# Two intermediates of a graph layer computed in place in their PSUM banks instead of in SBUF tiles

## What was changed

The SBUF tile v and the view h (over w_raw) are gone. `combine` writes v back over the sums in the PSUM bank that it reads, and `v_high` and `v_low` read it there. `hidden` writes H back into its bank, and `residual` and `last_residual` read it there. A bank is thus free for the next graph's `apply_1` only once its residual is done, and TensorE waits for `y_done` where it waited for `h_done`. `apply_2` into banks 2 and 3 waits for all of v. On VectorE the first residual is moved ahead of the last `hidden`, and one wait for `t_summed` goes.

```diff
-        v = sb("v", [P, NB, D])
-        h = w_raw[:, :, :, :].rearrange("p k h c -> p (k h c)")[:, 0:NB * D].rearrange("p (b d) -> p b d", b=NB)
...
 def apply_1(g4, u, b, sources=range(NB), bank=None):
-                        pe.wait_ge(h_done, done(g4, b - 3))
+                        pe.wait_ge(y_done, done(g4, b - 3))
...
 def apply_2(g4, u, b, sources=range(NB)):
-                pe.wait_ge(v_ready, done(g4, max(sources) + 1))
+                pe.wait_ge(v_ready, done(g4, max(sources) + 1 if is_last(g4) or b < 2 else NB))
...
             for sources in (ALL[:2], ALL[2:]):
-                for b in ALL[:3]:
+                for b in ALL[:2]:
                     apply_2(ONE, 0, b, sources)
+            apply_2(ONE, 0, 2)
...
             for b in ALL[:3]:
-                pe.wait_ge(h_done, done(ONE, b + 1))
+                pe.wait_ge(y_done, done(ONE, b + 1))
                 apply_2(LAST4, 1, b, ALL[:2])
...
-            pe.wait_ge(h_done, done(ONE, 4))
+            pe.wait_ge(y_done, done(ONE, 4))
...
-            def v_high(g4, u, half):
+            def v_high(g4, u, half, banks=None):
-                nc.scalar.activation(v_hi_of(g4)[:, rows, :], v[:, rows, :], ACT.Copy).then_inc(vh_ready, 2)
+                banks = ps_u[:, rows, :] if banks is None else banks
+                nc.scalar.activation(v_hi_of(g4)[:, rows, :], banks[:, :, 0:D], ACT.Copy).then_inc(vh_ready, 2)
...
 def combine(g4, u, half, banks=None):
-                    nc.vector.scalar_tensor_tensor(v[:, b, :], banks[:, b % 2, 0:D], rcp[u][:, b:b + 1],
+                    nc.vector.scalar_tensor_tensor(banks[:, b % 2, 0:D], banks[:, b % 2, 0:D], rcp[u][:, b:b + 1],
                                                    c_one[u][:, b, 0:D], ALU.mult, ALU.add).then_inc(v_done, 1)
...
-            def v_low(g4, u, half):
+            def v_low(g4, u, half, banks=None):
-                nc.vector.tensor_tensor(v_lo_of(g4)[:, rows, :], v[:, rows, :],
+                banks = ps_u[:, rows, :] if banks is None else banks
+                nc.vector.tensor_tensor(v_lo_of(g4)[:, rows, :], banks[:, :, 0:D],
                                         v_hi_of(g4)[:, rows, :].bitcast(F32), ALU.subtract).then_inc(v_ready, 2)
...
 def hidden(g4, u, b):
-                nc.vector.scalar_tensor_tensor(h[:, b, :].rearrange("p (h d) -> p h d", h=2),
-                                               ps_u[:, b, 0:D].rearrange("p (h d) -> p h d", h=2), rcp[u][:, b:b + 1],
-                                               g0_of(g4, u)[:, b, :, 0:HD], ALU.mult, ALU.add).then_inc(h_done, 1)
+                rows = ps_u[:, b, 0:D].rearrange("p (h d) -> p h d", h=2)
+                nc.vector.scalar_tensor_tensor(rows, rows, rcp[u][:, b:b + 1], g0_of(g4, u)[:, b, :, 0:HD], ALU.mult,
+                                               ALU.add).then_inc(h_done, 1)
...
 def residual(g4, b):
-                nc.vector.scalar_tensor_tensor(y_of(g4)[:, b, :], h[:, b, :], 0.0, x_in_of(g4)[:, b, :], ALU.max,
+                nc.vector.scalar_tensor_tensor(y_of(g4)[:, b, :], ps_u[:, b, 0:D], 0.0, x_in_of(g4)[:, b, :], ALU.max,
                                                ALU.add, accum_out=y_sum[:, b:b + 1]).then_inc(y_done, 1)
...
             times_adj(4, 1, 1)
-            dve.wait_ge(t_summed, 4)
             hidden(0, 0, 0)
...
 def step(g4, u):              # VectorE
                 alpha_low(g4 + 4, 1 - u, 1)
+                hidden(g4, u, 1)
+                hidden(g4, u, 2)
+                residual(g4, 0)
+                hidden(g4, u, 3)
                 for b in range(1, NB):
-                    hidden(g4, u, b)
-                for b in range(NB):
                     residual(g4, b)
...
             alpha_low(ONE, 0, 1)
-            for b in range(2, NB):
-                hidden(TWO, 1, b)
-            for b in range(NB):
+            hidden(TWO, 1, 2)
+            residual(TWO, 0)
+            hidden(TWO, 1, 3)
+            for b in range(1, NB):
                 residual(TWO, b)
```

More of the change, by code:

```diff
@@ L1096, in _ @@
             finish(LAST // PAR - 1, TWO, 1)
-            v_high(LAST4, 1, 0)
+            v_high(LAST4, 1, 0, ps_b)
             deviations(ONE, 0)
-            v_high(LAST4, 1, 1)
+            v_high(LAST4, 1, 1, ps_a)
             normalise(ONE, 0)
@@ L1405, in _ @@
             residual(ONE, 2)
-            v_low(LAST4, 1, 0)
+            v_low(LAST4, 1, 0, ps_b)
             row_sums(LAST4, 1, 1, ps_a)
@@ L1411, in _ @@
             residual(ONE, 3)
-            v_low(LAST4, 1, 1)
+            v_low(LAST4, 1, 1, ps_a)
             def last_residual(b):
                 dve.wait_ge(h_done, done(LAST4, b + 1))
-                nc.vector.scalar_tensor_tensor(y_last[:, b, :], h[:, b, :], 0.0, x_last[:, b, :], ALU.max, ALU.add)\
+                nc.vector.scalar_tensor_tensor(y_last[:, b, :], ps_u[:, b, 0:D], 0.0, x_last[:, b, :], ALU.max, ALU.add)\
                     .then_inc(last_y, 1)
```

## What the kernel has to compute

```python
Xw = X @ Wv + bv
e = leaky_relu(sj[:, None, :] + si[:, :, None] + ab[0], negative_slope=0.2)   # sj, si: Xw @ halves of aw
alpha_matrix = A * exp(e)
transition = alpha_matrix / (sum(alpha_matrix, axis=-1, keepdims=True) + 1e-12)
H, Xk = 0, X
for k in range(3):
    H = H + Xk @ Wk[k] + bk[k]
    Xk = einsum('bij,bjd->bid', transition, Xk)
x = layernorm(x + relu(H))
```

## The kernel as it stood

| | before |
|---|---|
| device time, median of 3 (lowest to highest) | 353.68 us (353.66 to 353.71) |
| the profiled execution's own time, and its span | 352.45 us, 350.7 us |
| TensorE busy | 322.7 us, 92% |
| VectorE busy | 309.3 us, 88% |
| ScalarE busy | 253.8 us, 72% |
| GpSimd busy | 257.0 us, 73% |
| TensorE idle, waiting for v_lo | 16.4 us in 11 waits, longest 2.4 |
| TensorE idle, waiting for al_lo | 2.8 us in 2 waits |
| VectorE idle, waiting for TensorE before denom | 13.3 us in 13 waits |
| v_lo in the chain that ended last | 10% of the span |
| granted TensorE clock, mean | 0.992 |

### Profiler output for the unedited kernel

How to read it: one execution, slowest core, us unless ns; L and a number is a source line. 1 busy time by engine, 2 the same in 40 slices (tenths; PEclk the granted TensorE clock), 3 DMA queues, 4 the chain that set the end, 5 groups by cost and what they waited for, 6 DMA issues and landing times.

```text
span 350.7 us, 7386 instructions
## 1 busy us (share of the span) xinstructions
PE 322.7 (92%) x2270; PEld 310.3 (88%) x2270; DVE 309.3 (88%) x584; ACT 253.8 (72%) x532; POOL 257.0 (73%) x314
## 2 busy tenths in 40 slices
PE   8988899989989989899898989989899899999991
PEld 8876898989979979799897979979799899999991
DVE  2797987988999899998989989899998989997964
ACT  3658557668787778778787786778778869587753
POOL 1849589989797997979799797997979492812223
PEclk9999999989999999999999999999999999999998
DMA  7635042262352415334262543315335250623013
GB/s 262 279 120 151 3 179 93 77 232 83 140 193 102 170 61 212 120 120 161 75 228 75 171 158 120 150 60 210 120 126 187 109 178 15 233 104 133 3 61 120
DMA packets 13773, 47.25 MB, mean 135 GB/s; under 512 B 1839, under 2 KB 3637, under 8 KB 11701
## 3 DMA queue, kind: packets, MB, share of 16 engines
q1 hardware_dynamic: 11029, 38.84, 31.8%
q10 hardware_dynamic: 2720, 8.13, 6.0%
HBM read 38.54 MB, written 8.42 MB: 134 GB/s over the span
## 4 chain that ended last, share of the span: by engine, by line
PE 74%; DVE 17%; ACT 3%; issue 2%; POOL 2%; DMA 1%; POOLq 0%; DVEq 0%; ACTq 0%
DVE v_lo L1207 10%; PE ps_u L675 9%; PE ps_u L691 8%; PE ps_u L679 8%; PE ps_u L677 8%; PE ps_u L692 7%; PE ps_u L693 7%; PE ps_a L591 3%; PE ps_a L592 3%; PE ps_a L593 3%; PE ps_b L591 3%; PE ps_b L593 3%; PE ps_b L592 3%; DVE c_one L1151 2%; DVE alpha L1174 2%
## 5 line engine op out<-in xcount | busy, mean ns | idle before, releaser
L691 PE MATMUL ps_u<-v_hi,al_hi 128*128 128x256 f32 x240 | 68.9, 287 | 16.4 <-DVE v_lo L1207 16.4
L675 PE MATMUL ps_u<-g_hi,al_hi 128*128 128x258 f32 x240 | 70.0, 292 | 3.2 <-DVE al_lo L1180 2.8
L679 PE MATMUL ps_u<-g_hi,al_lo 128*128 128x258 f32 x240 | 68.2, 284 | 0.0
L677 PE MATMUL ps_u<-g_lo,al_hi 128*128 128x256 f32 x240 | 68.2, 284 | 0.0
L692 PE MATMUL ps_u<-v_lo,al_hi 128*128 128x256 f32 x240 | 67.7, 282 | 0.0
L693 PE MATMUL ps_u<-v_hi,al_lo 128*128 128x256 f32 x240 | 67.5, 281 | 0.0
L691 PEld LDWEIGHTS ps_u<-v_hi,al_hi 128*128 128x128 f32 x240 | 45.2, 188 | 20.7 <-DVE v_lo L1207 20.7
L1174 DVE SCALAR_TENSOR_TENSOR alpha<-alpha,factors,adj_in 128x512 f32<-128x512 f32 x64 | 56.5, 922 | 3.7 <-ACT alpha L919 3.7
L927 ACT ACTIVATE al_hi<-alpha 128x1024 fp32r<-128x1024 f32 x32 | 33.9, 1063 | 28.3 <-DVE alpha L1174 18.3
L675 PEld LDWEIGHTS ps_u<-g_hi,al_hi 128*128 128x128 f32 x240 | 46.0, 192 | 5.3 <-issue 2.4
L1229 DVE SCALAR_TENSOR_TENSOR y<-w_raw,x_in 128x256 f32<-128x256 f32 x60 | 49.4, 870 | 0.9 <-ACT res L951 0.8
(11 more groups left out here) (190 smaller groups left out, 923.8 us busy)
## 6 DMA issues: line engine op xcount, KB each, us to landing
adj_in<-adjT_dram SPq DMA_DIRECT2D x16, 1024.0 KB, 4.9
x_in<-x_dram SPq DMA_DIRECT2D x15, 512.0 KB, 3.3
xT_raw<-xT_dram SPq DMA_DIRECT2D x14, 512.0 KB, 3.2
out_dram<-res ACTq DMA_DIRECT2D x14, 512.0 KB, 4.3
si_wide<-si_row SPq DMA_DIRECT2D x15, 256.0 KB, 3.5
w_raw<-Wk_dram SPq DMA_DIRECT2D x2, 256.0 KB, 3.5
s_raw<-xT_dram SPq DMA_DIRECT2D x1, 512.0 KB, 4.8
xT_raw<-x_dram SPq DMA_DIRECT2D x1, 512.0 KB, 4.1
```

The lines of the kernel that those rows point to most:

```text
L675: nc.tensor.matmul(bank[:, 0:U1], al_hi[u][:, j, cols], g2_hi[u][:, j, :], start=j == 0, stop=False)
L677: nc.tensor.matmul(bank[:, 0:D], al_hi[u][:, j, cols], g2_lo[u][:, j, :], start=False, stop=False)
L679: end = nc.tensor.matmul(bank[:, 0:U1], al_lo[u][:, j, cols], g2_hi[u][:, j, :], start=False, stop=j == NB - 1)
L691: nc.tensor.matmul(bank, al_hi[u][:, j, cols], v_hi[:, j, :], start=j == 0, stop=False)
```

## Expected

Two chains, TensorE's and VectorE's, were taken to nearly tie in steady steps of about 21 us; +9.6 us for the new wait less 2 to 3 us at the ends gave +7 us, 360.7 us, 80% range 351 to 366.

## Measured

Run time went up by 1.9%.

The changed kernel takes 360.43 us (359.97 to 361.17, 4 runs) against 353.69 us (353.66 to 353.71, 4 runs): slower by 1.9%, ratio 1.0193, 95% interval 1.0172 to 1.0213. The interval lies wholly above 1, so the loss is clear; whether it is more than 2% is not.

The account below looks back on a forecast made before the run.

Parts of the forecast that it names:

- v in PSUM: In steady steps, two v_lo take 1.4 us, not 3.48, so TensorE's 1.47 us wait before the second application goes.
- What the new wait costs: Next matrix's first application waits for residual 0, starting at 197.95, not 197.23: 0.8 us in each of 12 steps, +9.6 us.
- The ends: First and last matrices, whose v_lo waits shrink without the new wait, give back 2 to 3 us.
- The way to the other side: Shifted schedule keeps VectorE's times and al_lo off GpSimd's sums: chain loses 1.2 us, about 346 us; faster given 0.22.

## Review

### Why the direction and the sum were right, and where the step behind them was wrong

**The main cause.** The kernel went from 353.7 to 360.4 us because the gain from v in PSUM (16 us) is smaller than what H in PSUM costs (23 us), and that cost is a wait. A PSUM bank that holds H is free for the next graph only after the residual has read it, and VectorE reaches the first residual late, behind al_lo (the low part of alpha) and two hiddens. TensorE then sits idle 1.7 to 2.3 us in each steady step (23.8 us in 13 waits). With that wait alone added to a kernel that has v in PSUM and H in SBUF, the time went from 337.2 to 365.0 us. With two hiddens and residual 0 put ahead of the second half of al_lo (1.2 us) the changed kernel took 347.6 us.

**v in PSUM.** Said: v_lo would take 0.7 us and TensorE's 1.47 us of waiting for it would go. Right: 683 ns, no wait left, and with H put back in SBUF, and TensorE waiting for hidden again, the kernel took 337.2 us, 16 us less than before. The Trainium skill's page "SBUF — State Buffer", in its section "Who interferes with whom", states that a VectorE instruction with two SBUF inputs contends with a GpSimd one that reads SBUF, and one with at most one SBUF input, outside the two-port performance modes, does not. The traces agree: beside GpSimd's s_lo two v_lo took 3.48 us with both inputs in SBUF and 1.28 us with one in PSUM, and the residual took 870 ns before the change, 818 ns with H in SBUF and the new wait, and 416 ns with H in its bank.

**What the new wait costs.** Said: the chain through the exponentials, 8.8 us of VectorE work, two hiddens and a residual starts the next application 0.7 us later than before, or 0.8 with contention, in each of 12 steps, 9.6 us in all. This is the step that failed. The chain was the right one, but its term was too large: 8.8 us was its length in the old schedule, with 0.1 to 0.3 us allowed for the first alpha products running beside GpSimd's s_lo. In the changed kernel the second pair of alpha products took 1.40 us and the first half of al_lo 1.21 us; they had taken 2.12 and 1.76, beside GpSimd's sums into s_raw. Those sums now ran beside the first pair, which took 2.42 us or 1.90 where it had taken 1.40. From the first alpha product to al_lo's end it was 8.6 us in one kind of step and 8.1 in the other. So a step without a fall of the clock grew from 20.97 us to 21.0 or 21.6, that is by 0 to 0.6 us and by 0.4 on average (3.3 us in eight steps, in the changed kernel with TensorE's gap filled by matmuls whose results nobody reads), and not by 0.8.

**What made up for it.** The prediction had no term for TensorE's clock. Behind each steady idle of 2.3 us it fell to 1.2 GHz for some 3.4 us, and the way to the second application took 12.76 us where it takes 11.23 at the full clock, 1.5 us more. Three such falls lie between the applications at 93.06 and 267.38 us. With the gap filled the kernel took 356.5 us and the falls were gone. The eight steps between these applications took 6.7 us more than before the change, and 3.3 us more with the gap filled: so 3.3 us are the chain's and 3.4 the clock's. Each fall cost less than its 1.5 us, as the next wait was 0.6 us shorter. The Trainium skill's page "TensorE: Matmul & The Clock Gate", section "HAM oscillation — how this bites in real kernels", describes the same pattern, a wait that throttles the array so that the next burst starts cold, and prices it at half of the throttled time. An estimate by that page is 1.7 us for each stretch of 3.4 us; the trace has 1.5.

**The ends.** Said: 2 to 3 us come back in the first and last graphs. The first did give 2.1 us (its successor's first application at 46.07, not 48.16 us). The next step took it back with an idle of 3.8 us and a longer low clock, and the last steps gave nothing: from the application at 260.21 us to the end it was 90.5 us before, from its counterpart at 267.38 us it is 91.6. Four of the twelve steps that were to cost 0.8 us each lie in these two stretches, which were thus forecast at 3.2 us lost and 2 to 3 us back, 0.7 us in all; the traces have 1.6 us lost.

**The way to the other side.** Said: if the shifted schedule kept VectorE and GpSimd apart, the chain would lose 1.2 us and the kernel would win. That happened in part: what the second pair of alpha products and al_lo saved, 1.3 us, the first pair lost again by 1.0 us or 0.5, and the chain became 0.2 to 0.7 us shorter. It was not enough against a wait that now stood behind two hiddens and a residual.

So that 360.7 us was forecast and 360.4 measured is luck, as two errors cancel. For the eight steady steps 6.4 us were forecast, all of it chain. The traces have 3.3 us of chain, 3.1 less, and 3.4 us of clock, for which there was no term. With the 1.6 us of the ends the traces lose 8.3 us in all, where the medians lose 6.7.

### What to carry to other kernels

When an intermediate stays in its PSUM bank, look up the instruction that reads it last, find its place in the order of its engine, and ask who waits for the bank; the saved work counts only after that. Treat the two parts of such a change apart: here the one whose reader came early gained 16 us by itself, and the one whose reader came late lost 23 on top; with the late reader's wait in place the first was worth 8 us only. When a wait of an engine grows in a sum, ask too what TensorE's clock does behind it, and don't carry the length of a contended instruction over to a schedule that has shifted.

### What the runs showed of the hardware that was not expected

- Contention with GpSimd follows the moment, not the instruction. The same v_lo, from the same SBUF tiles, took 1510 ns on average before the change and 898 ns with only H moved to PSUM, while the rest of the schedule had slipped against GpSimd: two of them took 3.48 us beside s_lo, and 1.28 us when s_lo ended as they began. That the slip is the reason is read from the traces.
- The clock fell behind some idle times of 2.2 to 2.4 us and not behind others. In the changed kernel it fell behind all three of 2.3 us. With only the wait for the residual added to v in PSUM it fell behind 2.19 us (first application at 226.88), 2.28 us (138.18) and 2.37 us (161.34 and 250.05), but not behind another 2.28 us (205.41) nor behind 2.63 us (116.61), the longest of the steady ones; from both of these the way to the second application took 11.27 us. Behind a steady idle of 1.8 us or less it never fell. What decides between equal gaps was not settled.
- Behind each way that ran slow the next wait was 1.70 us and not 2.33, so that from 135 us on slow steps of 22.5 us and quick ones of 21.6 took turns. In the slow steps the first alpha products took 1.90 us, in the quick ones 2.42. That the slow way let GpSimd get ahead of VectorE would explain it, but was not tried by itself, and the low clock is not needed for a short wait: those of 1.80 and 1.70 us at 114.14 and 135.13 us stand behind ways of 11.3 us at the full clock.
- Writing back into the bank that is read costs 6 to 8 ns each: combine 488 ns and hidden 482 ns in place, 480 and 476 ns into SBUF.
